# A fused linear-attention and FFN layer: reordered first loads, copies, elu + 1 and FFN-matrix work moved between engines

**Profiler page.** One profiled execution on the slowest core, in us unless ns is written; L12 is line 12 of the kernel. 1 busy time (PEld: TensorE's weight loads), 2 busy tenths in 40 slices (PEclk: granted clock), 3 DMA queues, 4 the chain that ended last, 5 costly groups with the idle time before them and its releaser, 6 DMA issues.

```text
span 1278.5 us, 23299 instructions; the slowest of 8 cores (1273.9 to 1278.5 us)
## 1 busy us (share of the span) xinstructions
PE 1215.0 (95%) x8480; PEld 577.0 (45%) x8480; DVE 817.5 (64%) x1557; ACT 417.5 (33%) x714; POOL 296.7 (23%) x203
## 2 busy tenths in 40 slices
PE   0678899999999999999999999999999999999998
PEld 0233444444444444444444444444444444444444
DVE  3667666666666666666566666656666666755654
ACT  3333333333333333333333333333333333322221
POOL 5952222212212221221221122122112212221222
PEclk9989999999999999999999999999999999999999
DMA  9951754455356455446445544544554553343254
GB/s 199 200 123 27 178 128 120 127 149 101 123 149 101 131 141 143 101 128 149 101 125 147 131 110 132 149 99 125 149 106 130 137 149 91 84 108 99 63 136 133
DMA packets 225599, 160.52 MB, mean 126 GB/s; under 512 B 197712, under 2 KB 197968, under 8 KB 224976
## 3 DMA queue, kind: packets, MB, share of 16 engines
q1 hardware_dynamic: 222672, 150.64, 46.4%
q0 software_dynamic: 2816, 8.39, 4.1%
HBM read 85.59 MB, written 33.55 MB: 93 GB/s over the span
## 4 chain that ended last, share of the span: by engine, by line
PE 91%; DVE 4%; DMA 2%; ACT 2%; issue 1%; SPq 0%; DVEq 0%; ACTq 0%
PE G L355 33%; PE G L363 18%; PE G L377 17%; PE G L373 8%; PE K L388 4%; PE C L397 3%; PE C L412 2%; PE C L407 2%; PE S L423 2%; DMA xln<-x 2%; DVE esc L567 1%; ACT xn L709 1%; ACT esc L674 1%; DVE st L544 0%; DVE st L545 0%
## 5 line engine op out<-in xcount | busy, mean ns | idle before, releaser
L266 POOL TENSOR_TENSOR res<-res,bias 128x1024 f32<-128x1024 f32 x64 | 150.7, 2355 | 931.9 <-DMA res<-x 931.9
L567 DVE TENSOR_SCALAR esc<-esc 128x512 bf16<-128x512 bf16 x256 | 93.7, 366 | 376.7 <-ACT esc L674 376.1
L674 ACT ACTIVATE esc<-G 128x512 bf16<-128x512 f32 x256 | 152.7, 597 | 377.7 <-PE G L355 376.5
L355 PE MATMUL G<-xfm,wk_sb 128*128 128x512 bf16 x1024 | 244.5, 383 | 6.8 <-DVE phk L568 4.7
L363 PE MATMUL G<-wv_sb,xfm 128*128 128x512 bf16 x1024 | 244.6, 382 | 2.9 <-DVE res L602 2.7
L355 PE MATMUL G<-xfm,wq_sb 128*128 128x512 bf16 x1024 | 243.6, 382 | 1.8 <-DVE phq L568 1.1
L377 PE MATMUL G<-wo_sb,afm 128*128 128x512 bf16 x1024 | 241.9, 379 | 0.0
L577 DVE TENSOR_TENSOR sc<-C,const 128x1024 bf16<-128x1024 f32 x128 | 155.6, 1215 | 10.4 <-PE C L397 10.4
L355 PEld LDWEIGHTS G<-xfm,wk_sb 128*128 128x128 bf16 x1024 | 98.2, 99 | 126.2 <-issue 17.3
L377 PEld LDWEIGHTS G<-wo_sb,afm 128*128 128x128 bf16 x1024 | 100.1, 98 | 120.9 <-issue 0.3
L355 PEld LDWEIGHTS G<-xfm,wq_sb 128*128 128x128 bf16 x1024 | 97.9, 98 | 120.5 <-issue 9.7
(11 more groups left out here) (50 smaller groups left out, 819.5 us busy)
## 6 DMA issues: line engine op xcount, KB each, us to landing
xln<-x SPq DMA_DIRECT2D x64, 512.0 KB, 5.5
res<-x SPq DMA_DIRECT2D x64, 512.0 KB, 6.5
y<-res SPq DMA_DIRECT2D x64, 512.0 KB, 5.7
wk_sb<-wk POOLq DMA_DIRECT2D x8, 256.0 KB, 9.9
wq_sb<-wq POOLq DMA_DIRECT2D x4, 512.0 KB, 16.6
wv_sb<-wv POOLq DMA_DIRECT2D x2, 1024.0 KB, 21.2
wo_sb<-wo POOLq DMA_DIRECT2D x2, 1024.0 KB, 22.0
pk<-phk SPq DMA_TRANSPOSE x64, 3.4
```

The costliest lines, as they stand in the source:

```text
L266: gp.tensor_tensor(res[b % NR][:, :], res[b % NR][:, :], bias[:, :], ALU.add).then_inc(g_res, 1)
L355: mm = pe.matmul(bank[:, :], w[:, i, kc, :], xfm[m % 3][:, kc, :], start=(kc == 0), stop=(kc == 7))
L567: dv.tensor_scalar(e[:, :], e[:, :], 1.0, None, ALU.min)._wait_ge(a_exp, n + 1).then_inc(d_min, 1)
L674: ac.activation(esc[n % 4][:, :], bank[:, :], AF.Exp)._wait_ge(p_qk, n + 1).then_inc(a_exp, 1)
```

**Starting point.**

| what | value |
|---|---|
| time, median of the runs | 1278.94 us (1278.62 to 1487.1) |
| the profiled execution: time, span of its slowest core | 1280.06 us, 1278.5 us |
| busy: TensorE, VectorE, ScalarE, GpSimd | 95%, 64%, 33%, 23% |
| TensorE busy, 0 to 40 us and 40 to 120 us | 7.25 of 40 us, 62.61 of 80 us |
| TensorE busy, 160 to 1240 us | 1077.19 of 1080 us |
| DMA share of the core's engines, 10 to 70 us | 1.00 to 1.07 |
| granted TensorE clock, mean over the span | 0.994 |

**Task.**

```python
xn = layernorm(x)
# linear attention, 16 heads of 64, causal
phi_q, phi_k = elu(xn @ Wq.T) + 1.0, elu(xn @ Wk.T) + 1.0
v = xn @ Wv.T
def step(carry, inp):            # over the tokens
    S = S + pk_t[..., :, None] * v_t[..., None, :]
    z = z + pk_t
    num = einsum('bhd,bhde->bhe', pq_t, S)
    den = sum(pq_t * z, axis=-1, keepdims=True) + EPS
    return (S, z), num / den
attn = out @ Wo.T + bo
# FFN: complex matrix unfolded from two small factors
W_real, W_imag = unfold(G1_R, G2_R), unfold(G1_I, G2_I)     # 512 x 512
out_real = x_real @ W_real.T - x_imag @ W_imag.T + bias_real  # x = xn
out_imag = x_real @ W_imag.T + x_imag @ W_real.T + bias_imag
x = x + attn + concat([out_real, out_imag])
```

**Modification.** x is asked for first: the four first x chunks stand ahead of the FFN tables on the load queue, and GpSimd asks for the wk weights only when the third x chunk has landed, all eight at once, and then waits for the tables. The eight copies of the first transposes go from ScalarE to VectorE. The buffers of the statistics are four deep, not two. elu + 1 is min(exp(z), 1) + max(z, 0) before; after, ScalarE writes max(z, 0) over z in the PSUM bank, and VectorE computes min(max(z, 0) + 1, exp(z)) in one pass. Of the FFN matrix VectorE builds the imaginary total for three of four row blocks, not two (21 steps in place of 14, 1 or 4 a slot and one in slot -2), one of them in a buffer of att. The sum of the biases moves into the chunk loop of GpSimd.

```diff
@@ gpsimd
-                for i in range(2):
+                gp.wait_ge(l_x[2], 16)
+                for i in range(8):
                     gp.dma_start(wk[:, i, :, :], wk_d[i]).then_inc(l_wk[i], 16)
                 gp.wait_ge(l_tab, 2 * 16)
-                for i in range(2, 8):
-                    gp.dma_start(wk[:, i, :, :], wk_d[i]).then_inc(l_wk[i], 16)
...
-                    for i, total in enumerate((totR, totI) if p0 < 2 else (totR,)):
+                    for i, total in enumerate((totR, totI) if p0 == 0 else (totR,)):
...
-                    if p0 >= 2:
-                        gp.wait_ge(d_mat, 7 * (p0 - 1))
-                    im = totI if p0 < 2 else totI_v[p0 - 2]
+                    if p0 > 0:
+                        gp.wait_ge(d_mat, 7 * p0)
+                    im = totI if p0 == 0 else totI_v[p0 - 1]
@@ sync
-                load_x(0)
+                for k in range(NX):
+                    load_x(k)
                 sp.dma_start(tabA, g1_d).then_inc(l_tab, 16)
                 sp.dma_start(tabB, g2_d).then_inc(l_tab, 16)
-                for k in range(1, NX):
-                    load_x(k)
@@ vector
                 def stats(k):
-                    if k >= 2:
-                        dv.wait_ge(a_xn, k - 1)
-                        dv.wait_ge(d_agg, k - 1)
+                    if k >= 4:
+                        dv.wait_ge(a_xn, k - 3)
+                        dv.wait_ge(d_agg, k - 3)
...
-                    e = esc[n % 4]
-                    dv.tensor_scalar(e[:, :], e[:, :], 1.0, None, ALU.min)._wait_ge(a_exp, n + 1).then_inc(d_min, 1)
-                    dv.scalar_tensor_tensor(dst, bank[:, :].rearrange("p (j t) -> p j t", t=CH), 0.0,
-                                            e[:, :].rearrange("p (j t) -> p j t", t=CH), ALU.max, ALU.add
-                                            )._wait_ge(d_min, n + 1).then_inc(d_phi, 1)
+                    dv.scalar_tensor_tensor(dst, bank[:, :].rearrange("p (j t) -> p j t", t=CH), 1.0,
+                                            esc[n % 4][:, :].rearrange("p (j t) -> p j t", t=CH), ALU.add, ALU.min
+                                            )._wait_ge(a_relu, n + 1).then_inc(d_phi, 1)
...
+                def feature_major(k):
+                    dv.tensor_copy(xfm[(k // MC) % 3][:, :, cols(k)], T.rearrange("p (i t) -> p i t", t=128)
+                                   )._wait_ge(p_xT, k + 1).then_inc(d_xfm, 1)
...
                     if is_chunk(stat_chunk(s)):
                         stats(stat_chunk(s))
-                    if -9 <= s < -2:
-                        matrix_step(2 * (s + 9))
+                    if 0 <= s + 13 < AHEAD:
+                        feature_major(s + 13)
+                    if -9 <= s < -5:
+                        matrix_step(s + 9)
+                    if -5 <= s < -1:
+                        matrix_step(4 * (s + 6))
+                        matrix_step(4 * (s + 6) + 1)
...
-                    if -9 <= s < -2:
-                        matrix_step(2 * (s + 9) + 1)
+                    if -5 <= s < -1:
+                        matrix_step(4 * (s + 6) + 2)
+                        matrix_step(4 * (s + 6) + 3)
+                    if s == -2:
+                        matrix_step(20)
@@ scalar
                     ac.activation(esc[n % 4][:, :], bank[:, :], AF.Exp)._wait_ge(p_qk, n + 1).then_inc(a_exp, 1)
+                    ac.activation(bank[:, :], bank[:, :], AF.Relu)._wait_ge(a_exp, n + 1).then_inc(a_relu, 1)
...
-                def feature_major(k):
-                    ac.copy(xfm[(k // MC) % 3][:, :, cols(k)], T.rearrange("p (i t) -> p i t", t=128)
-                            )._wait_ge(p_xT, k + 1).then_inc(a_xfm, 1)
```

More of the change, by code:

```diff
@@ L102, in build @@
         rec = sb("rec", [128, 8], F32)
[L103 to L107, removed]
+        st6 = [sb(f"st6_{i}", [128, 12], F32) for i in range(4)]
+        mv = [sb(f"mv{i}", [128, 2], F32) for i in range(4)]
+        lnv = [sb(f"lnv{i}", [128, 1], F32) for i in range(4)]
+        rstd = [sb(f"rstd{i}", [128, 1], F32) for i in range(4)]
+        nmr = [sb(f"nmr{i}", [128, 1], F32) for i in range(4)]
         epsc = sb("epsc", [128, 1], F32)
@@ L122, in build @@
         prod, totR, totI, prod_v = lent[:, 0:512], lent[:, 512:1024], lent[:, 1024:1536], lent[:, 1536:2048]
-        totI_v = [res[2][:, 0:512], res[2][:, 512:1024]]
+        totI_v = [att[1][:, :].bitcast(F32), res[2][:, 0:512], res[2][:, 512:1024]]
         bf_tmp = res[1]
@@ L146, in build @@
         d_mat = sem("d_mat")
-        d_min, d_phi, d_mask = sem("d_min"), sem("d_phi"), sem("d_mask")
+        d_xfm, d_phi, d_mask = sem("d_xfm"), sem("d_phi"), sem("d_mask")
         d_den, d_rec, d_att, d_k, d_fin = sem("d_den"), sem("d_rec"), sem("d_att"), sem("d_k"), sem("d_fin")
         a_ln, a_rstd, a_xn, a_exp = sem("a_ln"), sem("a_rstd"), sem("a_xn"), sem("a_exp")
-        a_v, a_sh, a_warm, a_xfm = sem("a_v"), sem("a_sh"), sem("a_warm"), sem("a_xfm")
+        a_v, a_sh, a_warm, a_relu = sem("a_v"), sem("a_sh"), sem("a_warm"), sem("a_relu")
         g_bias, g_mul, g_sum, g_m, g_res = sem("g_bias"), sem("g_mul"), sem("g_sum"), sem("g_m"), sem("g_res")
@@ L248, in _ @@
                     gp.wait_ge(g_m, 3 * p0 + 3)
[L249 to L252, removed]
                 for b in range(NCH):
                     if b < AHEAD:
-                        gp.wait_ge(a_xfm, b + 1)
+                        gp.wait_ge(d_xfm, b + 1)
                     else:
@@ L263, in _ @@
                                      ).then_inc(g_xd, 1)
+                    if b == 0:
+                        gp.wait_ge(l_bias, 32)
+                        gp.tensor_tensor(bias[:, :], bias[:, :], bf_tmp[:, :], ALU.add).then_inc(g_bias, 1)
+                        gp.wait_ge(g_bias, 1)
                     gp.wait_ge(l_r[b % NR], 16 * (b // NR + 1))
@@ L344, in project @@
                     if g == 0 and m < 2:
-                        pe.wait_ge(a_xfm, 4 * m + 4)
+                        pe.wait_ge(d_xfm, 4 * m + 4)
                     elif g == 0:
@@ L383, in shared_product @@
                         pe.wait_ge(g_m, 12)
-                        pe.wait_ge(a_xfm, AHEAD)
+                        pe.wait_ge(d_xfm, AHEAD)
                     else:
@@ L433, in transposes @@
                     else:
-                        pe.wait_ge(a_xfm, k)
+                        pe.wait_ge(d_xfm, k)
                     for i in range(8):
@@ L537, in stats @@
                 def stats(k):
-                    if k >= 2:
-                        dv.wait_ge(a_xn, k - 1)
-                        dv.wait_ge(d_agg, k - 1)
+                    if k >= 4:
+                        dv.wait_ge(a_xn, k - 3)
+                        dv.wait_ge(d_agg, k - 3)
                     dv.wait_ge(l_x[k % NX], 16 * (k // NX + 1))
-                    x, t = xln[k % NX], st6[k % 2]
+                    x, t = xln[k % NX], st6[k % 4]
                     dv.bn_stats(t[:, 0:6], x[:, 0:512]).then_inc(d_bn, 1)
                     dv.bn_stats(t[:, 6:12], x[:, 512:1024]).then_inc(d_bn, 1)
-                    dv.bn_aggr(mv[k % 2][:, 0:2], t[:, :])._wait_ge(d_bn, 2 * k + 2).then_inc(d_agg, 1)
+                    dv.bn_aggr(mv[k % 4][:, 0:2], t[:, :])._wait_ge(d_bn, 2 * k + 2).then_inc(d_agg, 1)
                 def mean_by_std(k):
-                    i = k % 2
+                    i = k % 4
                     dv.scalar_tensor_tensor(nmr[i][:, 0:1], mv[i][:, 0:1], -1.0, rstd[i][:, 0:1],
@@ L584, in quotient @@
                     i = 2 * c + h
+                    if i == 2:
+                        dv.wait_ge(g_m, 12)
                     view = C[:, :].rearrange("p (k w) -> p k w", k=2)[:, :, 0:264].rearrange("p k (j w) -> p k j w", w=66)
@@ L608, in finish_shared @@
                     dv.tensor_tensor(r, r, K1[:, :], (ALU.add, ALU.subtract)[h])._wait_ge(p_k, b + 1).then_inc(d_k, 1)
+                def feature_major(k):
+                    dv.tensor_copy(xfm[(k // MC) % 3][:, :, cols(k)], T.rearrange("p (i t) -> p i t", t=128)
+                                   )._wait_ge(p_xT, k + 1).then_inc(d_xfm, 1)
                 def matrix_step(j):
-                    p0, i = 2 + j // 7, j % 7
-                    total = totI_v[p0 - 2]
+                    p0, i = 1 + j // 7, j % 7
+                    total = totI_v[p0 - 1]
                     if j == 0:
@@ L694, in inv_std @@
                 def inv_std(k):
-                    i = k % 2
-                    if k >= 2:
-                        ac.wait_ge(a_xn, k - 1)
+                    i = k % 4
+                    if k >= 4:
+                        ac.wait_ge(a_xn, k - 3)
                     ac.activation(lnv[i][:, :], mv[i][:, 1:2], AF.Ln, bias=epsc[:, 0:1], scale=1.0
@@ L703, in normalize @@
                 def normalize(k):
-                    i = k % 2
+                    i = k % 4
                     if k >= AHEAD + 2:
-                        ac.wait_ge(l_xT[i], nth_x(k - 2))
```

(8 more changed lines are left out.)

**After the run.** The edit hardly moved the run time (-0.18%).

The changed kernel takes 1276.95 us (median), the kernel before 1278.88: a ratio of 0.9982, 95% interval 0.9974 to 0.9990. That is a gain of about 2 us where 19 were forecast, and outside the stated range.

What follows compares the result with a forecast made beforehand. TensorE was taken to bound the middle (busy 1077 of 1080 us), leaving only the ramp to win: 9 to 10 us to the first projection plus 10 in the slots, about 20, less 1 for the relu, gives 1260 us, range 1248 to 1271.

Steps and rivals of the forecast that it cites:

- the stated range: Whole kernel: predicted time between 1248 and 1271 us, around 1260 us.
- The first projection at about 28 us, 9 to 10 us earlier: Ramp start: x ahead of tables and weights and freer statistics bring the first projection from 37.80 to about 28 us.
- Slots of four groups from 10 to 8.7 us, another 10 us: Ramp, projections ahead of the attention: less VectorE work shortens each slot from 10 to about 8.7 us, gaining another 10 us.
- a minimum of 717 ns a group, 22 us: Ramp, VectorE: the 31 minimums of elu + 1, 717 ns each, go away, 22 us of busy time.
- eight copies and seven steps of about 1 us: Ramp, VectorE: work that comes in, eight copies and seven more matrix steps, about 1 us each.
- The 79 us for 32 groups: Ramp before the change: 32 projection groups, the last taken to start at 114.94 us, need some 79 us for 61 of matmul.
- Seven more matrix steps of about 1 us each: Ramp, VectorE: the larger share of the FFN matrix adds seven steps of about 1 us.
- 1 us for the relu in the even stretch: Steady state: exp, relu, add-min end some 0.33 us later, against about 0.45 us of slack; 1 us charged in all.
- The rival that a longer relu would cost 0.6 us in each slot: Steady state: relu outlasts exp, some 60 slots wait 0.6 us, 36 us, ending at 1295; slower by over 2%: 0.05.

**Why the prediction was wrong: VectorE's work was summed, and its order was not followed.**

The main cause of the small gain is the larger share of the FFN matrix on VectorE, whose matrix steps (one instruction each, most of 0.7 to 1.6 us) rose from 14 to 21. The other parts of the change are worth about 10 us; the seven steps more, and their place in the last slots of the ramp, cost 7.6. With the matrix divided as in the kernel before and all else as changed, the kernel takes 0.9924 of the time before (0.9906 to 0.9942), about 1269 us; with the whole change 0.9982. Without any steps on VectorE (three of four blocks of the imaginary matrix left out) it is 0.9914, so the 14 steps, two a slot, cost about 1 us, and the seven more did not come so cheaply. Whether it is their number or their crowding was not separated.

The distance of 17 us to the forecast has a second part of the same size, which the change did not add but left in place: a wait for the normalization in the first three slots, worth 8.5 us of time. Without both, the kernel is 15 us faster (1261.71 us, three blocks of the imaginary matrix left out).

Point by point:

- **The first projection at about 28 us, 9 to 10 us earlier.** The direction and the reason were right, the size was not: 30.2 us in place of 36.6, a gain of 6.4 (means of the cores). With only the first loads put back in their old order it returned to 35.3. The x load in the chain is the fifth chunk's; it was asked for at 13.08 us, when the first chunk was normalized, and took 10.20 us, beside eight weight loads that GpSimd asks for from 11.58 us on. That these loads lengthen it was not tested. So it is not among the loads that the new order puts first, and the prediction did not see that, nor that the first projection, which needs four chunks, stands behind the fifth one's statistics (VectorE idle for 3.86 us before them).
- **Slots of four groups from 10 to 8.7 us, another 10 us.** This is the step that failed. The eight slots took 80.2 us after and 82.2 before. I had added up what VectorE would be rid of (a minimum of 717 ns a group, 22 us) and what would come (eight copies and seven steps of about 1 us), as if only the busy sum mattered; that sum gives 7 us, not the 10 that I booked. The 79 us for 32 groups were misread too, since the group at 114.94 us is the 30th; to the end of the last one it is 83. TensorE waits for single results in VectorE's queue, and two of them stayed behind other work:
  - In the first three slots TensorE waited 8.9 us in all (core 0) for normalized chunks; before, 10.0. The mean-by-std step (mean times 1/std of a chunk, 0.15 to 0.4 us) still stood behind three phis (VectorE's pass for elu + 1), statistics, a copy and a matrix step. With this step and the normalization at the head of the slot, and nothing else altered, these slots fell from 35.4 to 27.6 us and the kernel to 1268.44 us.
  - In the last five slots up to four matrix steps, in the last one five, stood among four phis. GpSimd had waited 32 us for the first seven steps and then built its own blocks beside them; a step that takes 0.69 us alone took up to 1.57, and TensorE once stood idle for 2.92 us until a phi behind two such steps gave its bank free. These slots grew from 42.4 to 44.8 us, and with the matrix divided as before they were 40.1.
- **Seven more matrix steps of about 1 us each.** The duration was near, the price was not. The last four steps also ended behind the first scores, where they delayed phis and masks: 44.7 us from the first scores to the third macro tile, 41.7 before, 40.8 with the matrix divided as before. The prediction had no term for this stretch.
- **1 us for the relu in the even stretch.** The chain was read rightly: exp, relu and add-min end some 0.3 us later, and in the slot that was looked at the next projection starts 0.16 us later. Over the whole stretch it cost 2.0 us (1115.2 to 1117.2), and with elu + 1 as before the stretch returned to 1115.1. The rival that a longer relu would cost 0.6 us in each slot did not come: it takes 582 ns, exp 597.
- **What the new elu + 1 brought.** With elu + 1 alone put back the kernel took 1284.17 us, 7 us more than the changed one; in the ramp the minimums were worth 9.6 us, with 21 matrix steps beside them. The forecast had no time for this part alone; its 10 us for the slots rested on it, and they were won and lost again.

Sum over the means of the cores: 6.4 us to the first projection and 2.0 in the eight slots, less 3.0 behind the scores and 2.0 in the even stretch, is 3.4 us of span. The slowest core, which sets the time, stood 2.8 us above the mean before and 3.3 after, so its span fell by 2.9; the medians of all runs fell by 1.9, for the two executions that were profiled took 1280.06 and 1277.23 us, 1.2 and 0.3 above their medians. Against the forecast that is 3 us short to the first projection, 8 in the eight slots, 3 behind the first scores and 1 in the even stretch. The 1261.71 us of the kernel without both is near the 1260 forecast, but whether the whole work fits into that time, with the matrix divided as before and the normalization first, was not run. The change left the order of the first slots as it was and lengthened the queue in the last.

Another explanation, that the loads hold the ramp, is refuted for the first three slots: with the normalization first they ran in 27.6 us at a DMA share of 1.06 with the same loads. For the way to the first projection the loads do count: with their old order it takes 5.1 us longer. What the copies on VectorE and the deeper statistics did alone was not tried.

**What to carry to other kernels.**

- When work is moved onto an engine that feeds the bottleneck, don't add up its busy time: for each result that the bottleneck waits for, list what now stands in front of it in that engine's queue, slot by slot, and put the short steps that others wait for first.
- Before work is moved from one helper engine to another, look at whether the two will read SBUF at the same moment, and spread the moved pieces thinly: 14 steps at two a slot cost about 1 us here, 21 with four a slot at the end cost 7.6 us more.
- A ramp is best compared by cutting both timelines at the same events on all cores; a gain of 10.8 us and a loss of 7.4 looked like "no change" in the total.

**What the runs showed of the hardware.**

- An elementwise VectorE instruction with two f32 inputs in SBUF (128x512) took in the changed kernel 0.69 us alone and up to 1.57 us beside GpSimd's, the first one 0.69 to 3.18 by core; GpSimd's own add went from 1.26 to 1.53. A VectorE instruction of the same size with one input in PSUM and one in SBUF kept to 0.68 to 0.69 us. The mean-by-std step (128x1), with two inputs in SBUF too, took 0.15 us alone and up to 3.30 us (with no matrix steps on VectorE) beside a GpSimd that was busy for 9.08 of 10 us. The Trainium skill, "SBUF — State Buffer", section "Who interferes with whom", says that a VectorE instruction with two SBUF inputs contends with a GpSimd instruction that reads SBUF, and that one with at most one SBUF input, outside the two-port modes, does not. This case's trace agrees: 1.57 us against 0.69, and 0.68 for the phi.
- The relu from PSUM into PSUM (f32, 128x512) took 582 ns on ScalarE, exp from PSUM into SBUF as bf16 597 ns. The Trainium skill, "ScalarE: Activation LUTs", section "Step-by-step: what each stage is for", says that a ScalarE result goes faster to PSUM than to SBUF; no run here shows it, since function and type differ too: a copy of the same size from PSUM to SBUF as bf16 took 586 ns.
- After a wait of 5.05 us for transposes, matmuls of 512 columns took 329 ns each on average, at a mean granted clock of 0.66 over 10 us; with the wait removed the clock stayed at 1.00 through all three slots. So this wait was paid a second time by slower matmuls after it. The kernel without matrix steps on VectorE has a wait of 5.20 us in its second slot, and again 0.66 (50 to 60 us). After the changed kernel's next wait, of 2.64 us, the clock was 1.00 (50 to 60 us) and the matmuls took 222 ns each.
